# A decoder layer on one core: how eight PSUM banks are shared between attention scores and the next batch's projections

**Profile.** The page is one execution under the profiler, slowest core; times in us unless marked ns, Lnnn a source line. Parts: engine busy times, 40 slices in busy tenths (PEclk is TensorE's granted clock), DMA queues, the critical chain, the costliest instruction groups (busy, mean ns, idle before and its releaser), DMA issues. The chain is left out here.

```text
span 1825.0 us, 21814 instructions
## 1 busy us (share of the span) xinstructions
PE 1299.7 (71%) x6641; PEld 639.7 (35%) x6641; DVE 937.6 (51%) x3290; ACT 698.2 (38%) x1266; POOL 637.8 (35%) x448
## 2 busy tenths in 40 slices
PE   5577988976989976989978989683002777777750
PEld 3312322332323331322332222452001666666640
DVE  3274685664675674685677762380000544444436
ACT  1203556643556643556645657320000222222210
POOL 2522321002321002321000000137774888888873
PEclk9758999997999987999988989896555989898875
DMA  7547314139114139114120010596333888988876
GB/s 250 161 125 254 112 55 122 39 71 342 37 55 122 39 71 343 35 55 122 39 72 13 1 36 1 173 267 227 131 131 138 140 158 162 159 163 159 157 108 225
DMA packets 181016, 231.37 MB, mean 127 GB/s; under 512 B 18336, under 2 KB 169376, under 8 KB 179360
## 3 DMA queue, kind: packets, MB, share of 16 engines
q1 hardware_dynamic: 117808, 146.83, 27.6%
q0 software_dynamic: 33792, 46.42, 14.1%
q10 hardware_dynamic: 29296, 36.57, 6.1%
HBM read 112.45 MB, written 117.32 MB: 126 GB/s over the span
## 5 line engine op out<-in xcount | busy, mean ns | idle before, releaser
L598 ACT ACTIVATE probs<-ps 128x512 f32<-128x512 f32 (+1 forms) x832 | 469.0, 600 | 413.9 <-PE ps L532 413.1
L443 DVE CUSTOM_DVE_ANT_0 ps<-ps,bias 128x401 f32<-128x401 f32 (+1 forms) x768 | 416.2, 610 | 231.8 <-PE ps L436 230.2
L532 PE MATMUL ps<-q_aug,k_flat 99*128 99x512 bf16 (+1 forms) x832 | 319.6, 398 | 99.4 <-issue 68.5
L436 PE MATMUL ps<-k_flat,q_aug 96*128 96x401 bf16 (+1 forms) x1024 | 339.2, 358 | 45.6 <-DVE mx L443 32.1
L1235 POOL DMA_INDIRECT sum_dram<-early,rows x192 | 298.5, 1554 | 78.0 <-issue 38.1
L436 PEld LDWEIGHTS ps<-k_flat,q_aug 96*128 96x128 bf16 x1024 | 101.4, 99 | 376.1 <-DVE mx L443 269.7
L543 PE MATMUL ps<-probs,v_aug 128*17 128x512 f32 (+1 forms) x1664 | 226.4, 617 | 0.5 <-ACT probs L598 0.5
L228 POOL TENSOR_TENSOR rstd<-ve,power 128x4 f32<-128x4 f32 x12 | 12.4, 1032 | 583.6 <-DVE ve L215 583.6
L1098 PE MATMUL ps<-ident,rows 128*128 128x128 f32 x384 | 64.6, 295 | 181.4 <-DMA rows<-xs_dram 181.1
L443 DVE CUSTOM_DVE_ANT_0 ps<-ps,bias_next 128x401 f32<-128x401 f32 (+1 forms) x256 | 138.3, 611 | 74.6 <-PE ps L436 74.6
L1192 ACT COPY early<-ps 128x512 f32<-128x512 f32 x96 | 56.3, 586 | 292.4 <-PE ps L1098 292.3
(11 more groups left out here) (186 smaller groups left out, 1268.6 us busy)
## 6 DMA issues: line engine op xcount, KB each, us to landing
xs_dram<-no_row ACTq DMA_DIRECT2D x3, 10368.0 KB, 47.2
rows<-xs_dram SPq DMA_DIRECT2D x96, 324.0 KB, 3.7
k_flat<-k_dram SPq DMA_DIRECT2D x16, 1200.8 KB, 7.9
mask_sb<-in_mask SPq DMA_DIRECT2D x16, 800.5 KB, 7.4
k_dram<-parts SPq DMA_DIRECT2D x24, 384.0 KB, 3.0
w_flat<-sum_dram SPq DMA_DIRECT2D x16, 512.0 KB, 8.8
w_flat<-in_up_w SPq DMA_DIRECT2D x30, 256.0 KB, 6.1
w_flat<-in_down_w SPq DMA_DIRECT2D x15, 512.0 KB, 6.0
```

The lines of the kernel that those rows point to most:

```text
L436: nc.tensor.matmul(ps[:, n % MAX_BANKS, 0:w], q_aug[0:ROWS, slot, j, t * P:(t + 1) * P], k_aug[0:ROWS, slot, j, c0:c0 + w], start=True, st ...
L443: nc.vector.tensor_tensor_reduce(out=ps[:, n % MAX_BANKS, 0:w], in0=ps[:, n % MAX_BANKS, 0:w], in1=terms[:, t, c0:c0 + w], scale=1.0, scal ...
L532: last = nc.tensor.matmul(ps[0:w, bk, :], k_aug[:, SLOT[g], j, k * P:k * P + w], q_aug[:, SLOT[g], j, :], start=not masked, stop=True, ski ...
L598: nc.scalar.activation(probs[0:KW[k], n % PRING, :], ps[0:KW[k], score_banks[n % len(score_banks)], :], ACT.Exp, scale=HD ** -0.5).then_in ...
```

**Old kernel.**

| | before |
|---|---|
| median of 3 runs | 1834.25 us (1831.15 to 1834.27) |
| the profiled execution | 1826.84 us, span 1825.0 us |
| PE busy | 1299.7 us (71%) |
| DVE busy | 937.6 us (51%) |
| ACT busy | 698.2 us (38%) |
| POOL busy | 637.8 us (35%) |
| first score tile to last | 154.4 to 1141.3 us |

**Reference program.**

```python
# x: (4, 512, 256), ctx: (4, 1601, 256), mask: (4, 1, 512, 1601)
q = (query @ Wq.T).reshape(b, q_len, h, hd)      # h = 16, hd = 16
k = (key @ Wk.T).reshape(b, k_len, h, hd)
v = (value @ Wv.T).reshape(b, k_len, h, hd)
product = jnp.einsum('bqhd,bkhd->bhqk', q, k)
product = jnp.where(mask == 0, jnp.float32(-1e+20), product) / jnp.sqrt(hd)
out = jnp.einsum('bhqk,bkhd->bqhd', jax.nn.softmax(product, axis=-1), v)
```

**Patch.** The scores go through three banks instead of two, the steps through one instead of two. The tiles at whose end the steps stand are set anew: no tile has two steps any more, and most neighbours are two tiles apart. The parts of the norm move one tile later. A batch has the same instructions as before.

```diff
-SCORE_BANKS = [4, 5]
-STEP_BANKS = [3, 6]
+SCORE_BANKS = [3, 4, 5]
+STEP_BANKS = [6]
...
-STEP_TILES = [1, 2, 3, 4, 5, 5, 7, 7, 9, 10, 11, 13, 15, 17, 18, 19, 21, 22, 24, 26, 28, 30,
-              32, 34, 35, 37, 38, 39, 49, 50]
+STEP_TILES = [1, 2, 3, 4, 5, 6, 7, 8, 10, 11, 12, 14, 16, 18, 20, 21, 22, 24, 26, 28, 30, 32,
+              34, 36, 38, 40, 42, 44, 49, 50]
...
-NORMS_AT = {11: [0], 12: [1], 15: [2], 16: [3]}
+NORMS_AT = {12: [0], 13: [1], 16: [2], 17: [3]}
```

**Estimate beforehand.** The prediction took VectorE to bound most of the attention. 1834 us plus 63 for meetings plus 4 for steps behind ScalarE's, less 17 for the third score bank, gave 1884, set to 1874 us for overlap; range 1842 to 1900.

**Outcome.** New time over old: 1.053, so slower.

The changed kernel takes 1928.3 us (1921.1 to 1933.3, 4 runs), the kernel before on the same chip 1832.7 us. The ratio is 1.053, with a 95% interval of 1.050 to 1.056. The prediction had the direction, but it put the time at 1874 us and its upper bound at 1900 us.

What follows compares the result with a forecast made beforehand.

Steps and rivals of the forecast that it cites:

- That VectorE sets the pace, and that TensorE would have to wait for it to drain its chunks and take the step before: Over most of the attention VectorE is the limit; at a tile's end TensorE waits for three banks drained and the piece taken.
- The 4 us allowed for steps that ScalarE takes: Steps behind one that ScalarE takes wait little; 4 us added for them in all.
- 1.9 us of VectorE idle for each meeting, 63 us in all: At 11 tile ends a batch, 33 in all, drain and taking no longer run under the step: 63 us added.
- the forecast's own sum of 1884 us: Whole kernel: 1834 + 63 + 4 - 17 = 1884 us, before any allowance for overlapping waits.
- 17 us off by the third score bank: In tiles without maximum chunks, where ScalarE sets the pace, its idle time between exponents shrinks: 17 us off.
- 0.8 us a tile for 21 tiles: Third score bank's gain in tiles without maximum chunks: 0.8 us each, 7 such tiles in each of 3 batches.
- Overlap that would bring 1884 down to 1874 us: Some of the new waits overlap idle time that was there anyway, so the sum is lowered to 1874 us.
- The strongest way to the other side, a VectorE nearly drained at a tile's end: Meetings cost under 0.3 us and the third bank also shortens tiles with steps: 1815 us; chance of faster 0.11.

**Why the prediction had the direction right and the size wrong.**

The main cause of the 96 us is the single bank for the projection steps. A step must now wait until the one just before it has been taken out of the bank, and VectorE takes it only behind all its chunks of that tile; such a wait is called a meeting here. With the new places of the steps (the tiles at whose end they stand) alone, the kernel took 1832.9 us; with these places and the single bank, 1940.9 us, 108.0 us more. The third bank for the scores then takes 12.6 us off, which gives the 1928.3 us. The new places by themselves cost nothing that can be told (1832.9 against 1832.0 us).

- **That VectorE sets the pace, and that TensorE would have to wait for it to drain its chunks and take the step before: right.** The trace after shows these waits, 33 of them, with 56.7 us. With VectorE taking the step ahead of the chunks, on the same banks and places, the kernel took 1836.6 us. Three of the 33 were in the kernel before already (4.0 us), which the prediction overlooked; they are gone when the new places stand with two step banks. The 4 us allowed for steps that ScalarE takes were 2.1 us.
- **1.9 us of VectorE idle for each meeting, 63 us in all: the step that failed.** It took the step behind the wait to last as long as ever, and so put a loss of TensorE's clock at nothing. It did not last as long: after 1.80 us in which TensorE stood still, the granted clock was 0.50 (1.2 GHz), and the four products of a step took 3.49 us instead of 1.88 us. VectorE idled 5.06 us at such a place and not 1.49 us, 3.57 us more where 1.9 were forecast. When idle products kept TensorE busy during the waits, this step ran at a clock of 1.00, a stretch of 229.5 us of the first batch at 0.99 instead of 0.90, and the kernel took 1903.3 us instead of 1940.9 us. So of the 108.0 us at least 37.6 us (uncertain by some 8 us) are the clock, 1.14 us a meeting. The other 70.4 us, 2.1 us a meeting, are the wait itself, with the idle products' own cost if they have any; that share the forecast had nearly right, with 63 us and 4 us. The 37.6 us on top of the forecast's own sum of 1884 us would have made about 1922 us. The Trainium skill, TensorE: Matmul & The Clock Gate, Part 1, says that half rate is the default state of this engine and that activity releases it. The trace agrees: the granted clock was 0.50 in the step behind the wait, and 1.00 again in the next chunks and scores.
- **17 us off by the third score bank: right in kind, probably too large in size.** It was worth 12.6 us with the waits there, with an uncertainty of some 8 us that does not exclude 17, and about 9 us (0.49%, with an uncertainty of some 0.3%) without them. The pause of ScalarE between exponents, 0.49 us in a tile without chunks, is gone in the trace after; the forecast had counted 0.8 us a tile for 21 tiles, and 12.6 us are 0.6 us for each.
- **Overlap that would bring 1884 down to 1874 us: wrong way.** That discount had no row behind it, and the runs show no such gain: with the clock kept up by idle products, the single bank cost 70.4 us, and the forecast had 67 us before the discount.
- **The strongest way to the other side, a VectorE nearly drained at a tile's end: did not happen.** In the trace after, it had three chunks to go at each of the 33 meetings, the one in work included.

What stays open is why the clock falls earlier behind one wait than behind another. In the changed kernel four full products behind a wait of 1.80 us took from 2.67 to 3.68 us, by how much of them ran at the lower clock, and behind the longest waits, 1.86 us ahead of the step at tile 8, the clock stayed at 1.00 in all three batches (the products of that step took 1.57 us each time). So the length of the wait does not decide it alone, and no run separates what else does.

**What to carry to other kernels.**

A bank (or any buffer) that is shared by one producer and a slower consumer has to be judged by where in the consumer's program its release stands: here the release stood behind five or six reductions, and moving it ahead of them, without any more memory, took the loss from 96 us to 5 us. When TensorE gets a wait of some 2 us that it did not have before, count the work behind it at both levels of the clock, as the loss may be twice the wait: here VectorE, which TensorE feeds, idled 3.57 us more behind a wait of 1.80 us. And a change made of three parts is best taken apart at once: here one part lost 108 us, one gained 12.6 us and one did nothing.

**What the runs showed of the hardware that was not expected.**

- TensorE's granted clock fell from 1.00 to 0.50 behind a single wait of 1.80 us that followed a stretch of work at VectorE's pace (busy 1.92 of the 3.50 us ahead of and in the wait), and also behind one of 1.51 us, in two of three batches, when VectorE took the step ahead of its chunks. Of the 33 waits of 1.33 to 1.86 us in the changed kernel, 23 had the fall before or within the step's products, 6 within about 1 us behind a step of 0.66 us, and 4 had none for over 25 us.
- More work made the kernel faster: 9 products of 512 columns that nobody reads, ahead of each of 33 waits, took 37.6 us off 1940.9 us. In the window of the step behind one of them the granted clock was 1.00, and the four products of the step took 1.99 us.
